# Input order at the start, and three small jobs moved between VectorE, GpSimd and ScalarE

### What is the reference?

```python
ctx = causal_ema(x, tau_ctx)                       # h = alpha*h + x_t over the tokens
wg = sigmoid(concat([x, ctx]) @ Wg.T + bg)
gated = x * wg
h1 = gelu(x @ Wn1.T + bn1)
mod = 0.5 + sigmoid(h1 @ Wn2.T + bn2)              # 4 modulations
traces = [causal_ema(gated * mod[..., n], tau[n]) for n in range(4)]
temporal = sum(traces[n] * softmax(blend)[n] for n in range(4))
gate = sigmoid(temporal @ Wtemp.T + btemp)
soma = gelu(x @ Wsoma.T + bsoma)
out = (soma * gate) @ Wout.T
x = x + layernorm(out) * gamma + beta              # eps 1e-5
# then a per-subject linear layer, a Laplacian step, and three MLPs 512-2048-512, mixed
```

### What was edited?

The own tokens and the gate weights are issued chunk by chunk first, then `wn1`, and then the prefix as one transfer of 1 MB with one semaphore. ScalarE, GpSimd and VectorE take their prefix work after all own and gate-weight chunks. ScalarE rounds all context weights, then three chunks of the own context, then the first hidden block. Three of the four low halves of `temporal` go from VectorE to GpSimd, whose bias gathers move behind `blend(3)`. The row sums of the output weights, a reduction on VectorE, become four ScalarE copies in place with `accum_out`, and their scaling another.

```diff
@@ -289,7 +289,7 @@
     pre_group, pre_sig, pre_gated = sem("pre_group"), sem("pre_sig"), sem("pre_gated")
     mod_pre_group, mod_pre_in, mod_pre_done = sem("mod_pre_group"), sem("mod_pre_in"), sem("mod_pre_done")
     weights_done, carry_group, carry_read = sem("weights_done"), sem("carry_group"), sem("carry_read")
-    xp_loaded = [sem(f"xp_loaded{k}") for k in range(K)]
+    xp_loaded = sem("xp_loaded")
     xo_loaded = [sem(f"xo_loaded{k}") for k in range(K)]
     raw_loaded = [sem(f"raw_loaded{n}") for n in range(RAW_SLOTS)]
     w_hi_done, w_lo_done, w_lo_first = sem("w_hi_done"), sem("w_lo_done"), sem("w_lo_first")
@@ -314,7 +314,6 @@
     mix_done, mix_hi_done, mix_lo_done = sem("mix_done"), sem("mix_hi_done"), sem("mix_lo_done")
     out_group, squared, squares_added = sem("out_group"), sem("squared"), sem("squares_added")
     mean_group, std_done = sem("mean_group"), sem("std_done")
-    centred_mean = sem("centred_mean")
     x1_done, x1_hi_done, x1_lo_done, x1_lo_late = sem("x1_done"), sem("x1_hi_done"), sem("x1_lo_done"), sem("x1_lo_late")
     l1_group, x2_done = sem("l1_group"), sem("x2_done")
     side_summed, side_hi_done, side_lo_done = sem("side_summed"), sem("side_hi_done"), sem("side_lo_done")
@@ -469,9 +468,8 @@
         for k in range(K):
             sp.dma_start(x[:, k, OWN], d["xo"][:, k, :]).then_inc(xo_loaded[k], 16)
             sp.dma_start(raw_of(WGX)[:, k, :], d["wg"][0][:, k, :]).then_inc(wgx_loaded[k], 16)
-            if k == K - 1:
-                sp.dma_start(wn1, d["wn1"].rearrange("p k h -> p (k h)")).then_inc(wn1_loaded, 16)
-            sp.dma_start(x_prefix[:, k, 0:NT], d["xp"][:, k, :]).then_inc(xp_loaded[k], 16)
+        sp.dma_start(wn1, d["wn1"].rearrange("p k h -> p (k h)")).then_inc(wn1_loaded, 16)
+        sp.dma_start(x_prefix[:, :, 0:NT], d["xp"]).then_inc(xp_loaded, 16)
         load(RAW_AT[WGC])
         sp.dma_start(identity[:, :], d["identity"]).then_inc(identity_loaded, 16)
         load(RAW_AT[SOMA])
@@ -550,15 +548,16 @@
             act.activation(xo_hi[:, k, OWN], x[:, k, OWN], ACT.Copy).then_inc(xo_hi_done, 1)
             act.wait_ge(wgx_loaded[k], 16)
             act.activation(w(WGX)[0][:, k, :], raw_of(WGX)[:, k, :], ACT.Copy).then_inc(wgx_hi_done, 1)
-            act.wait_ge(xp_loaded[k], 16)
+        act.wait_ge(xp_loaded, 16)
+        for k in range(K):
             act.activation(xp_hi[:, k, 0:NT], x_prefix[:, k, 0:NT], ACT.Copy).then_inc(xp_hi_done, 1)
         load_table(ACT.Gelu, 0)
-        own_context_hi(0)
-        context_weights_hi(0)
+        for k in range(K):
+            context_weights_hi(k)
+        for k in range(K - 1):
+            own_context_hi(k)
         h1_part(0)
-        for k in range(1, K):
-            own_context_hi(k)
-            context_weights_hi(k)
+        own_context_hi(K - 1)
         h1_part(1)
         act.wait_ge(extras_x, 1)
         act.activation(xo_hi[:, :, 0:EX], x[:, :, 0:EX], ACT.Copy).then_inc(xo_ex_hi, 1)
@@ -597,10 +596,15 @@
         t_part(0)
         prefix_sigmoid(0)
         weight_hi(TEMP)
+        wait_raw(act, OUT)
+        for k in range(K):
+            ins = act.activation(raw_of(OUT)[:, k, :], raw_of(OUT)[:, k, :], ACT.Copy, accum_out=w_sum[:, k:k + 1])
+        act_chain(ins)
         prefix_sigmoid(1)
+        act_settled()
+        act_chain(act.activation(w_mean[:, :], w_sum[:, :], ACT.Copy, scale=-1.0 / E))
+        act_settled()
         t_part(1)
-        act.wait_ge(centred_mean, 1)
-        wait_raw(act, OUT)
         for k in range(K):
             ins = act.activation(raw_of(OUT)[:, k, :], raw_of(OUT)[:, k, :], ACT.Identity, bias=w_mean[:, k:k + 1])
         act_chain(ins)
@@ -846,27 +851,34 @@
         prefix_context_lo(2)
         prefix_context_lo(3)
         pool.wait_ge(cp_lo_done, K)
+        def t_part(k):
+            pool.wait_ge(t_hi_done, k + 1)
+            pool.tensor_tensor(t_lo[:, k, OWN], temporal[:, k, OWN], f(t_hi[:, k, OWN]), ALU.subtract).then_inc(t_lo_done, 1)
+
         blend(0)
         gate_x(2)
+        t_part(0)
         weight_lo_by_chunk(SOMA)
         gather(W1)
         blend(1)
         gate_x(3)
+        t_part(1)
+        weight_lo_by_chunk(TEMP)
+        blend(2)
+        t_part(2)
+
+        wait_raw(pool, W1)
+        pool.wait_ge(identity_loaded, 16)
+        for k in range(K):
+            diagonal = raw_of(W1)[:, k, cols_of(k)]
+            pool.tensor_tensor(diagonal, diagonal, identity[:, :], ALU.add).then_inc(residual_added, 1)
+        blend(3)
         pool.wait_ge(rows_ready, 1)
         pool.indirect_dma_start(b1[:, :], None, d["b1"], bass.IndirectOffsetOnAxis(ap=row_at[:, 0:1], axis=0))\
             .then_inc(b1_loaded, 16)
         for n in range(SIDES):
             pool.indirect_dma_start(b1_beside[:, n, :], None, d["b1"], bass.IndirectOffsetOnAxis(ap=side_row_at[:, n:n + 1], axis=0))\
                 .then_inc(b1_loaded, 16)
-        weight_lo_by_chunk(TEMP)
-        blend(2)
-
-        wait_raw(pool, W1)
-        pool.wait_ge(identity_loaded, 16)
-        for k in range(K):
-            diagonal = raw_of(W1)[:, k, cols_of(k)]
-            pool.tensor_tensor(diagonal, diagonal, identity[:, :], ALU.add).then_inc(residual_added, 1)
-        blend(3)
         pool.wait_ge(t_lo_ex, 1)
         weight_lo(OUT)
         weight_lo_by_chunk(W1)
@@ -1005,20 +1017,17 @@
             ins = dve.tensor_tensor(blend_w[:, n, :], blend_exp[:, n, :], blend_max[:, :], ALU.mult)
         chain(ins)
         def prefix_context(k):
-            dve.wait_ge(xp_loaded[k], 16)
+            dve.wait_ge(xp_loaded, 16)
             context(ctx_p[:, k, 0:NT], x_prefix[:, k, 0:NT], k, 0.0).then_inc(cp_done, 1)
-
-        def split_wn1():
-            dve.wait_ge(wn1_loaded, 16)
-            chain(dve.tensor_copy(wn1_hi, wn1))
-            settled()
-            dve.tensor_tensor(wn1_lo, wn1, f(wn1_hi), ALU.subtract).then_inc(wn1_done, 1)
 
         split_wn2()
         for k in range(K):
             weights_lo(k)
-            if k == K - 1:
-                split_wn1()
+        dve.wait_ge(wn1_loaded, 16)
+        chain(dve.tensor_copy(wn1_hi, wn1))
+        settled()
+        dve.tensor_tensor(wn1_lo, wn1, f(wn1_hi), ALU.subtract).then_inc(wn1_done, 1)
+        for k in range(K):
             prefix_context(k)
         extra_tokens()
         dve.wait_ge(cp_done, K)
@@ -1066,13 +1075,6 @@
             for e in range(EXTRAS):
                 dve.tensor_tensor(weights[:, :, D * (1 + e):D * (2 + e)], mod_prefix[:],
                                   picks[:, :, e:e + 1].to_broadcast([P, BLOCKS, D]), ALU.mult).then_inc(weights_done, 1)
-
-        def centre_out():
-
-            wait_raw(dve, OUT)
-            chain(dve.tensor_reduce(w_sum[:, :], raw_of(OUT)[:], AX_X, ALU.add))
-            settled()
-            dve.tensor_scalar(w_mean[:, :], w_sum[:, :], -1.0 / E, None, ALU.mult).then_inc(centred_mean, 1)
 
         def gate_prefix(n):
             i = PRE_ORDER[n]
@@ -1196,11 +1198,8 @@
             if k == 1:
                 gate_prefix(0)
                 prefix_weights()
-                centre_out()
             if k == K // 2:
                 gate_prefix(2)
-            if k:
-                t_part(k - 1)
 
         last, tr = temporal[:, K - 1, OWN], trace[(K - 1) % 2]
         dve.wait_ge(states_read, K)
```

### Where does the old version spend its time?

The page is one execution under the profiler, slowest core; times in us unless marked ns, Lnnn a source line. Parts: engine busy times, 40 slices in busy tenths (PEclk is TensorE's granted clock), DMA queues, the critical chain, the costliest instruction groups (busy, mean ns, idle before and its releaser), DMA issues.

```text
span 433.0 us, 5141 instructions; the slowest of 8 cores (423.0 to 433.0 us)
## 1 busy us (share of the span) xinstructions
PE 408.9 (94%) x2006; PEld 343.6 (79%) x2006; DVE 323.8 (75%) x487; ACT 153.4 (35%) x221; POOL 110.3 (25%) x111
## 2 busy tenths in 40 slices
PE   4879999599999989999999999999999999999997
PEld 4657877599989978888888888888888888887886
DVE  4569999988579897957567574778385835988965
ACT  2439733145777503405050523231322423040400
POOL 1437898934908680000000000000000000110000
PEclk9789999858999996999999999999999999999999
DMA  6990502301400002522221212152322222163002
GB/s 65 222 311 21 194 2 98 96 3 41 154 2 0 2 0 98 186 105 98 77 113 45 107 64 100 82 197 94 98 97 98 98 97 98 54 237 98 0 2 98
DMA packets 8284, 39.52 MB, mean 91 GB/s; under 512 B 1218, under 2 KB 1602, under 8 KB 4164
## 3 DMA queue, kind: packets, MB, share of 16 engines
q1 hardware_dynamic: 6868, 29.74, 21.5%
q0 software_dynamic: 1392, 9.44, 6.3%
HBM read 38.14 MB, written 1.05 MB: 91 GB/s over the span
## 4 chain that ended last, share of the span: by engine, by line
PE 70%; DVE 16%; ACT 4%; DMA 3%; SPq 3%; issue 2%; POOL 1%; ACTq 0%; DVEq 0%
PE psum L166 23%; PE psum L167 22%; PE psum L168 22%; DMA raw<-in_wg 3%; DVE trace L1189 2%; DVE a_lo L1349 2%; DVE trace L1172 2%; DVE x_prefix L1172 1%; DVE a_lo L1107 1%; PE psum L1664 1%; DVE a_lo L1039 1%; DVE x_prefix L1189 1%; SPq L474 1%; ACT w_hi L507 1%; POOL w_lo L763 1%
## 5 line engine op out<-in xcount | busy, mean ns | idle before, releaser
L166 PE MATMUL psum<-a_hi,w_hi 128*128 128x512 f32 (+4 forms) x556 | 205.7, 370 | 9.5 <-DVE x_prefix L1172 5.3
L167 PE MATMUL psum<-a_lo,w_hi 128*128 128x512 f32 (+4 forms) x556 | 203.1, 365 | 0.0
L168 PE MATMUL psum<-a_hi,w_lo 128*128 128x512 f32 (+4 forms) x556 | 202.7, 365 | 0.0
L166 PEld LDWEIGHTS psum<-a_hi,w_hi 128*128 128x128 f32 x556 | 107.5, 193 | 28.1 <-DVE x_prefix L1172 5.5
L168 PEld LDWEIGHTS psum<-a_hi,w_lo 128*128 128x128 f32 x556 | 107.4, 193 | 16.9
L167 PEld LDWEIGHTS psum<-a_lo,w_hi 128*128 128x128 f32 x556 | 107.5, 193 | 16.5
L1376 DVE SCALAR_TENSOR_TENSOR a_lo<-psum,a_hi 128x512 fp32r<-128x512 f32 x48 | 32.9, 689 | 61.5 <-ACT a_hi L733 61.5
L733 ACT ACTIVATE a_hi<-psum 128x512 fp32r<-128x512 f32 x48 | 28.7, 597 | 138.7 <-PE psum L168 138.6
L507 ACT ACTIVATE w_hi<-raw 128x2048 fp32r<-128x2048 f32 x27 | 51.5, 1908 | 16.2 <-DMA raw<-in_swi 7.3
L1381 DVE TENSOR_TENSOR w_lo<-raw,w_hi 128x2048 fp32r<-128x2048 f32 x21 | 47.9, 2282 | 0.0
L784 POOL DMA_INDIRECT raw<-in_wi,row_at x4 | 3.9, 971 | 167.2 <-DVE x_prefix L1390 167.2
(11 more groups left out here) (257 smaller groups left out, 468.0 us busy)
## 6 DMA issues: line engine op xcount, KB each, us to landing
raw<-in_swi SPq DMA_DIRECT2D x8, 1024.0 KB, 4.9
raw<-in_swo SPq DMA_DIRECT2D x8, 1024.0 KB, 4.9
raw<-in_g SPq DMA_DIRECT2D x3, 1024.0 KB, 5.0
x<-in_xo SPq DMA_DIRECT2D x4, 256.0 KB, 9.1
raw<-in_wg SPq DMA_DIRECT2D x4, 256.0 KB, 10.3
x_prefix<-in_xp SPq DMA_DIRECT2D x4, 256.0 KB, 10.3
raw<-in_wg SPq DMA_DIRECT2D x1, 1024.0 KB, 12.3
raw<-in_wsoma SPq DMA_DIRECT2D x1, 1024.0 KB, 11.7
```

Of the source, the lines that this page charges most:

```text
L166: pe.matmul(out, w_hi, x_hi, start=start, stop=False)
L167: pe.matmul(out, w_hi, x_lo, start=False, stop=False)
L168: return pe.matmul(out, w_lo, x_hi, start=False, stop=stop)
```

### What were the times without the change?

| | |
|---|---|
| measured time, median of 3 (range) | 433.06 us (430.66 to 433.88) |
| the profiled execution, its time | 434.76 us |
| span of the profiled core (slowest); all cores | 433.0 us; 423.0 to 433.0 us |
| busy: TensorE, VectorE, ScalarE, GpSimd | 408.9, 323.8, 153.4, 110.3 us |
| 0 to 30.6 us: TensorE busy | 19.83 us |
| 30.6 to 69 us: VectorE busy, granted clock | 37.33 of 38.4 us, 1.00 |
| 69 to 100 us: TensorE, VectorE, GpSimd busy; granted clock | 25.74, 29.15, 19.39 of 31 us; 0.75 |
| x own, gate-weight and prefix chunks, 256 KB each: issue to landing | 9.1, 10.3, 10.3 us |

### Did it help?

The edit cost 0.84% of the run time.

The changed kernel took 435.2 us (median of 20 runs, 432.97 to 458.39) and the kernel before, timed beside it, 433.49 us (20 runs); the ratio is 1.0084 with a 95% interval of 1.0051 to 1.0117. That ratio counts only runs within 1.5% of the fastest of the same kernel, and as the kernel before has one run of 427.17 us, nine of its 20 fall out; the medians of all runs stand at 1.004. In the profiled execution (435.88 us, slowest core 433.7 us) the clock of cores 4 and 5 was granted at 0.91 on the mean and that of the others at 0.97 to 0.98, so stages are read from the other six; in the executions where no core had such a clock the median was 434.3 us (12 of 21 executions, 432.97 to 435.45), which is 0.2% above the 433.49 us of the kernel before. There is no gain, and a loss of 0.2 to 1.2%, by what is compared.

What follows compares the result with a forecast made beforehand. VectorE's order was taken to set the pace in the first 100 us. Front +2.7 us and middle -1.6, -3 and -1 us made about -5 us, passed on to the end: 428.3 us, range 423 to 435.

Steps and rivals of the forecast that it cites:

- When the prefix lands: Start: the prefix, still the thirteenth quarter's worth of bytes, should land near 28.4 us, so earlier gate-product inputs pay nothing.
- 3.6 us of extra scans: Start, VectorE: four context scans instead of one after the prefix lands, 1.22 us each, put its later order back 3.6 us.
- 1 us for faster low halves of the own context: Start: low halves of the own context, no longer beside GpSimd's, give perhaps 1 us back.
- 2.7 us in all: Start: net cost of the new order, extra scans less faster low halves, +2.7 us.
- the strongest way to the other side: Start: prefix 3 us later, TensorE's half-clock restart 4 us more; front costs 8 us or more, 438 us; slower by over 1%: 0.17.
- no idle time ahead of the last soma block: Middle: VectorE's last-chunk products end about 4 us earlier, TensorE does not wait; from 87.2 to about 85.5 us, -1.6 us.
- the clock kept: Middle, TensorE: without idle time 12 small products run about twice as fast, some -3 us; next soma half, -1 us.
- The later order should pass it on.: After the middle: TensorE, then ScalarE, then TensorE should pass on the whole sum of about -5 us.

### Why was the prediction wrong?

The forecast was 428.3 us, with a range of 423 to 435 and faster as the likeliest; the kernel took 435.2 us against 433.49 us before, ratio 1.0084 (1.0051 to 1.0117). Below, "landing" is the moment at which VectorE can start on the last of the prefix inputs, and the "gated product" its step ahead of the first trace products; both are means over the cores.

**The main cause.** What the change freed on VectorE in the middle was lost again, at the start above all. The largest single cause is that small VectorE operations came to lie beside GpSimd's subtractions and took 1.2 to 1.3 us each instead of 0.15 to 0.23: five of them cost 4.3 us more at the start, and five others made TensorE wait in front of the temporal gate, which was worth 3.8 us. With the middle's moves alone the kernel took 430.73 us (ratio 0.9894), with the start's new order alone 437.01 us (1.0079). From the landing of the prefix to the end a core took 403.1 us before, 410.1 us with the start alone, 400.4 us with the middle alone, 408.1 us with both. The prefix landed 4.3 us earlier, which gives back most of the 5.0 us, so the sum is about nothing. With two groups of such operations moved to where GpSimd is idle, and the first hidden block early, the kernel took 424.42 us (ratio 0.9791), 398.7 us from the landing on.

**When the prefix lands.** The prediction put it at 28.4 us and called that unchanged. That was read on the slowest core, whose inputs were late (28.4; the mean of the eight was 23.7 us). As one transfer behind the rest it landed at 16.9 to 22.5 us. The slowest core sets the time, and there too the landing moved, from 28.4 to 22.5 us. This error was on the good side: it should have made the kernel faster than forecast.

**What the start costs from the landing on.** The prediction named 3.6 us of extra scans less 1 us for faster low halves of the own context, 2.7 us in all. Measured were 8.5 us (17.5 to 26.0). Both named terms are there: the scans cost 3.3 us more (four took 4.57 us instead of one 1.22), and the low halves took 2.5 us instead of 5.1, so 2.6 us came back. The failed step is what the sum left out, 7.7 us of it. First, 4.3 us: the scans push VectorE's five small operations on extra tokens and start values into the time in which GpSimd makes the low halves of the prefix and of the context weights, and they take 5.5 us in all instead of 1.2. With four of them moved ahead of the scans all five took 1.2 us again, 0.6 of it behind the landing, the way fell from 26.0 to 20.3 us, and the kernel took 430.25 us. Second, 3.4 us: ScalarE takes the first hidden block after the prefix, the context weights and three own contexts, so VectorE stands 1.9 us for it and 1.7 us for the modulations (0.2 us before); TensorE stands 7.1 us on core 0 and then runs the 12 modulation products at 1.2 GHz, 0.43 us apart instead of 0.23. How much of that is due to the block's place is open. With that block alone put early the way fell to 21.5 us, but 3.0 of the 4.5 us came from the small operations, which then met an idle GpSimd, and 1.5 us from VectorE's waits; with both moves it was 20.6 us, no less than with the first alone. The prediction's sentence about the strongest way to the other side had the idle TensorE and its restart at half clock, but tied them to a landing 3 us later, which did not come; that its 8 us for the start lie near the 8.5 is luck.

**The middle.** Of the forecast -5.6 us there (no idle time ahead of the last soma block, and the clock kept) both steps came true on core 0: the 5.3 us wait of TensorE is gone and its granted clock is 1.00 from 69 to 100 us, where it was 0.79 and 0.66. The forecast's own arithmetic has a slip there: the product that began at 87.17 us behind 5.26 us of idle time would, 2.7 us late and without that idle time, begin at 84.6 us and not at 85.5. The 2.7 us itself was mis-sized as above. VectorE now waits 2.5 us for GpSimd's sum of the last temporal chunk; TensorE had no idle time in that stretch. From the gated product to the end a core gained 3.5 us.

**"The later order should pass it on."** It passed on only part of it; this is the second step that failed. TensorE came earlier to the temporal gate and waited 6.9 us (core 0) for the low half of the row terms. Ahead of that on VectorE stand five operations on 2 columns, which took 0.15 to 0.23 us before and 1.2 us now. They did not come earlier themselves (98.8 us before, 100.9 us now, core 0); ScalarE's rounding of the layer weights did (100.3 to 96.5 us), and with it GpSimd's low halves of them, which had come 3.4 us after the start of the five and now run beside them. The wait is there with the middle's moves alone too (7.2 us). With only these five operations moved behind the mixes the kernel took 429.69 us, and the way from the gated product to the end fell from 382.1 to 378.3 us.

**Small operations beside GpSimd.** On VectorE an operation of 2 to 8 columns that fell beside GpSimd subtractions with 1.25 us per instruction took 1.2 to 1.3 us, except that the second of two neighbours often took 0.15 us; a 128x508 addition beside one 128x2048 subtraction of 4.97 us took 5.08 us. Operations that read one input from PSUM, as the trace products, kept their length (2.06 us for three, with GpSimd at work or not). The Trainium skill, SBUF — State Buffer, section "Who interferes with whom", says that a VectorE instruction with two SBUF inputs contends with a GpSimd instruction that reads SBUF; its section "Summary: rules for kernel authors" says that the second one to issue fully blocks until the first finishes. The trace agrees: the five side-bias operations start 1.22 to 1.27 us apart, about one GpSimd instruction each, whatever their own size. Copies and scalar multiplications with one tensor input were as long as the others.

**What stays open.** The size of the loss: in the executions without two cores at a mean clock of 0.91 the changed kernel's median stands 0.2% above the kernel before, the medians of all runs stand 0.4% apart, and the ratio with its interval says 0.5 to 1.2%. How much of VectorE's 3.6 us of waits at the start the hidden block's place causes is not isolated either. Whether the new order makes that clock likelier, as TensorE has less idle time in it, was not tried.

### What carries over to other kernels?

Before an engine's work is moved in time, look at what its tiny neighbours will run beside: five operations of 0.15 to 0.23 us took 6 us together when a GpSimd operation of 1.25 us stood in front of each. Gather such operations where GpSimd is idle, or behind what TensorE waits for. The same holds for a test of one move: here moving one ScalarE step changed when GpSimd was idle, and most of what it gained came from there. And price a reordering from the event it hangs on, core by core, not from the slowest core's absolute times: here the landing moved by 4.3 us one way, and the order behind it by 8.5 us the other.

### What did the runs show of the hardware?

- A VectorE operation of 2 columns took 0.15 to 0.23 us alone and 1.18 to 1.23 us beside GpSimd subtractions of about 1.25 us each.
- The same 3.25 MB of inputs were complete at 23.7 and 22.9 us (means over the cores of the two kernels with that order) when the prefix came in four pieces between the others, and at 19.4 to 21.1 us in the six kernels in which it came whole behind them (in two of these counted 0.5 us late). Single cores spread from 21.0 to 28.7 us and from 16.8 to 27.1 us. What in the order makes the difference was not isolated.
- On cores 4 and 5 of the changed kernel the granted clock was 0.79 from 45 to 165 us and 0.81 in its last 60 us (0.96 on cores 3 and 6 from 45 to 165 us), neither of the two levels of 1.2 and 2.4 GHz. The Trainium skill, TensorE: Matmul & The Clock Gate, in "Seeing it yourself", tells of a peak-current limit that takes a whole die to 13/16 of the clock. The level agrees with the trace (0.81); that only two cores of the die had it does not.
